# Banded attention behind a group norm: one division of the probabilities for each pair, and K kept behind all exponents

## The edit

VectorE's first half of the division no longer stands ahead of the addition of y: the whole pair's exponents are summed, inverted, multiplied and turned in four instructions behind it, with semaphores that count pairs and no longer halves. ScalarE keeps K of pair t+1 after the second half of the exponents of pair t. The last pair still goes in two halves.

```diff
@@ tensor
-                turned = pe.snap((t - 1).counts(2) + NONE_P)
+                turned = pe.snap((t - 1).counts() + NONE_P)
@@ scalar: exponent(pair, s)
-                    act.wait_ge(p_made, (pair - 1).over(1) * 2 + s + 1)
+                    act.wait_ge(p_made, (pair - 1).counts())
@@ scalar: step(t, b)
-                    keep_k(t + 1)
-                exponent(t, 1)
+                exponent(t, 1)
+                if exists(t + 1):
+                    keep_k(t + 1)
@@ vector
+            def divide(pair, count, blocks, e, p, cols):
+                sums = total[:, blocks]
+                dve.tensor_reduce(sums.rearrange("p (b n) -> p b n", n=BB), e, AX_X, ALU.add).then_inc(total_made, 1)
+                dve.wait_ge(total_made, count)
+                dve.reciprocal(sums, sums).then_inc(total_inverted, 1)
+                dve.wait_ge(total_inverted, count)
+                wide = sums.rearrange("p (b n) -> p b n", n=BB).unsqueeze(3).broadcast_to([P, e.shape[1], BB, KB])
+                dve.tensor_tensor(p, e, wide, ALU.mult).then_inc(p_made, 1)
+                dve.wait_ge(p_made, count)
+                dve.wait_ge(o_done, (pair - 1 + UNUSED).counts())
+                dve.transpose(probT[:, cols], prob[:, cols]).then_inc(p_turned, 1)
+
+            by_banks = prob[:].rearrange("p (b n k) -> p b n k", n=BB, k=KB)
+
+            def divide_exps(pair):
+                dve.wait_ge(exp_done, pair.counts(2))
+                divide(pair, pair.counts(), slice(0, NB), exps, by_banks, slice(0, NB * KB))
@@ vector: step(t, b)
                 gather(t)
-                divide_exps(t, 0)
                 take_nats(units[1:])
                 gather_rest(t)
                 if later(t - 1):
                     keep_y(t - 1)
-                divide_exps(t, 1)
+                divide_exps(t)
```

More of the change, by code:

```diff
@@ L631, in _ @@
             for s in range(TOGETHER):
-                weigh_v(Pair(LAST), 2 * LAST + s + 1 + NONE_P, (s,))
+                weigh_v(Pair(LAST), LAST + s + 1 + NONE_P, (s,))
             for s in range(TOGETHER):
@@ L674, in exponent @@
                     act.wait_ge(last_peak, s + 1)
-                    act.wait_ge(p_turned, (pair - 1).over(1) * 2 + s + 1 + NONE_P)
+                    act.wait_ge(p_turned, (pair - 1).counts() + NONE_P)
                     for n in range(HB * s, HB * (s + 1)):
@@ L1038, in keep_y @@
                     keep_y_row(pair, s)
-            def divide_exps(pair, s):
-                dve.wait_ge(exp_done, pair.over(1) * 2 + s + 1)
[L1042 to L1056, removed]
@@ new lines, in _, with divide_last @@
+            by_banks = prob[:].rearrange("p (b n k) -> p b n k", n=BB, k=KB)
+            def divide_exps(pair):
+                dve.wait_ge(exp_done, pair.counts(2))
+                divide(pair, pair.counts(), slice(0, NB), exps, by_banks, slice(0, NB * KB))
+            def divide_last(pair, s):
+                dve.wait_ge(exp_done, pair.over(1) * 2 + s + 1)
+                p = by_banks[:, HB // BB * s:HB // BB * (s + 1)]
+                divide(pair, pair.over(1) + s + 1, slice(HB * s, HB * (s + 1)), p, p, slice(HB * KB * s, HB * KB * (s + 1)))
@@ L1099, in last_step @@
                 mask_and_peak_by_rows(t)
-                divide_exps(t, 0)
+                divide_last(t, 0)
                 o_low(t - 1)
-                divide_exps(t, 1)
+                divide_last(t, 1)
                 keep_y(t - 1)
```

## The computation

```python
qkv = x2 @ w_in.T + b_in                     # x2: the normalised x as (256 rows, 256, 256)
q, k, v = (heads(t) for t in jnp.split(qkv, 3, axis=-1))
scores = jnp.einsum('bhid,bhjd->bhij', q, k) / jnp.sqrt(D)
scores = jnp.where(jnp.abs(i - j) <= 16, scores, -jnp.inf)
attn = jax.nn.softmax(scores, axis=-1)
out = jnp.einsum('bhij,bhjd->bhid', attn, v)
y = out.reshape(B * T, F, C) @ w_out.T + b_out
return x + y
```

## Where the time went without the edit

| What | Value |
|---|---|
| time, median of 3 (lowest to highest) | 1962.61 us (1962.4 to 1964.35) |
| the profiled execution: time, span | 1957.44 us, 1955.6 us |
| TensorE busy | 1922.8 us, 98% of the span |
| VectorE busy | 1702.5 us, 87% |
| ScalarE busy | 1077.1 us, 55% |
| GpSimd busy | 782.7 us, 40% |
| chain that ended last, TensorE's share | 94% |
| granted TensorE clock, mean of the span | 0.998 |
| swap of K, issue to landing (median) | 2.4 us |
| TensorE busy from 1050 to 1500 us | 450.0 of 450 us |

### One profiled run, no edit

The page is one execution under the profiler, slowest core; times in us unless marked ns, Lnnn a source line. Parts: engine busy times, 40 slices in busy tenths (PEclk is TensorE's granted clock), DMA queues, the critical chain, the costliest instruction groups (busy, mean ns, idle before and its releaser), DMA issues.

```text
span 1955.6 us, 100354 instructions
## 1 busy us (share of the span) xinstructions
PE 1922.8 (98%) x43220; PEld 1661.7 (85%) x43220; DVE 1702.5 (87%) x2630; ACT 1077.1 (55%) x2839; POOL 782.7 (40%) x519
## 2 busy tenths in 40 slices
PE   7889999999999999999999999999999999999999
PEld 7768888888888888888888888888888888888887
DVE  8979999999999999999988888888888888888887
ACT  0045555656565565656566565565656556565654
POOL 0034444344434434444444444434444443444432
PEclk9999999999999999999999999999999999999999
DMA  9968766666766667675565645555565555555553
GB/s 391 367 162 232 209 182 188 191 188 171 203 181 177 192 187 190 171 203 140 144 161 142 162 134 159 145 150 155 139 161 136 158 147 146 159 137 159 140 142 99
DMA packets 551737, 342.20 MB, mean 175 GB/s; under 512 B 284320, under 2 KB 547360, under 8 KB 547616
## 3 DMA queue, kind: packets, MB, share of 16 engines
q1 hardware_dynamic: 551712, 341.93, 62.5%
HBM read 203.43 MB, written 67.11 MB: 138 GB/s over the span
## 4 chain that ended last, share of the span: by engine, by line
PE 94%; DMA 2%; DVE 1%; ACT 1%; issue 1%; SPq 0%; POOL 0%; DVEq 0%; ACTq 0%
PE ring L446 82%; PE ps_o L446 11%; DMA stat_x<-in_x 2%; PE ring L457 2%; ACT ps_o L691 0%; DVE moments L841 0%; DVE x_turn L979 0%; DMA k_swap<-k_sb 0%; DVE oT L1017 0%; DVE folded L922 0%; SPq L360 0%; DVE prob L1051 0%; ACT prob L677 0%; DVE stat L934 0%; ACT w_hi L647 0%
## 5 line engine op out<-in xcount | busy, mean ns | idle before, releaser
L446 PE MATMUL ring<-xT,w_hi 128*128 128x512 f32 x3088 | 971.8, 396 | 1.0 <-ACT k_sb L660 0.7
L446 PEld LDWEIGHTS ring<-xT,w_hi 128*128 128x128 f32 x3088 | 561.1, 188 | 118.4 <-ACT k_sb L660 1.1
L446 PE MATMUL ring<-xT,w_lo 128*128 128x512 f32 x1544 | 607.0, 393 | 0.0
L691 ACT ACTIVATE ps_o<-score,peak 128x64 f32<-128x64 f32 x2032 | 505.0, 306 | 183.5 <-DVE oT L1017 177.4
L698 ACT ACTIVATE oT<-ps_o 128x1024 fp32r<-128x1024 f32 x127 | 130.7, 1029 | 576.0 <-PE ps_o L446 576.0
L772 POOL TENSOR_TENSOR res<-res,b_out 128x1024 f32<-128x1024 f32 x128 | 308.8, 2412 | 300.3 <-DMA res<-in_x 300.3
L785 POOL CAST xT<-x_turn 128x1024 fp32r<-128x1024 f32 x127 | 132.0, 1039 | 721.1 <-PE ring L446 713.9
L446 PE MATMUL ring<-wo_hi,oT 128*128 128x256 f32 x2064 | 374.7, 277 | 1.1 <-DVE oT L1017 0.6
L446 PEld LDWEIGHTS ring<-xT,w_lo 128*128 128x128 f32 x1544 | 289.9, 188 | 65.1
L446 PEld LDWEIGHTS ring<-wo_hi,oT 128*128 128x128 f32 x2064 | 321.0, 188 | 7.5 <-ACT q_sb L668 1.2
L787 POOL TENSOR_TENSOR xT<-x_turn,xT 128x1024 fp32r<-128x1024 f32 x127 | 303.1, 2387 | 10.2
(11 more groups left out here) (93 smaller groups left out, 1910.3 us busy)
## 6 DMA issues: line engine op xcount, KB each, us to landing
xr<-in_x SPq DMA_DIRECT2D x512, 128.0 KB, 3.1
res<-in_x SPq DMA_DIRECT2D x128, 512.0 KB, 4.0
out<-res SPq DMA_DIRECT2D x127, 512.0 KB, 3.1
k_swap<-k_sb SPq DMA_DIRECT2D x256, 144.0 KB, 2.4
stat_x<-in_x SPq DMA_DIRECT2D x32, 1024.0 KB, 7.3
nat_x<-in_x SPq DMA_DIRECT2D x32, 1024.0 KB, 6.1
q_swap<-q_sb SPq DMA_DIRECT2D x256, 128.0 KB, 2.4
w_in<-in_w_in_t SPq DMA_DIRECT2D x1, 768.0 KB, 7.5
```

The source lines that it names most:

```text
L446: return pe.matmul(o, l, r, start=start, stop=stop)
L691: last = act.activation(exps[:, n // BB, n % BB], score[:, n], ACT.Exp, bias=peak[:, n:n + 1], scale=-1.0)
```

## Expected

TensorE was taken to bound the kernel; links of 16.05 and 14.85 us alternate, so a pair takes 15.45 us, 1.17 more: 127 x 1.17 = 149 us, 2111 us. The prediction was 2108 us, range 2045 to 2135.

## On the chip

The edit cost 6.9% of the run time.

The changed kernel takes 2098.3 us, the median of four runs (2097.07 to 2099.45), against 1963.07 us before (1962.4 to 1964.35, four runs beside them): a ratio of 1.0686, 95% interval 1.0673 to 1.07. That is 135 us, or 135 / 127 = 1.07 us for each pair. The profiled execution has a span of 2095.0 us, 139.4 us more than before.

A forecast was written before the change was run, and what follows sets the result against it.

The forecast's parts named there:

- TensorE bounds the kernel, and work saved on VectorE gives nothing: In the steady part TensorE runs gapless, one pair each 14.28 us; VectorE's saving of about 0.5 us cannot shorten it.
- The later division alone makes TensorE wait 0.6 us a pair, 76 us: Before weighing V: the division behind y takes about 4.0 us, turned probabilities come at 1521.9, TensorE waits 0.6 us, 2038 us.
- K comes 14.65 us after the division's end: From the division's end through VectorE's work, all exponents, Q, K and its swap to the scores: 14.65 us.
- The two links alternate, so a pair takes 15.45 us: Division's end to weighing by late K, 16.05 us, alternates with weighing to next division's end, 14.85: 1.17 us more a pair.
- Q's later arrival at y's banks gives nearly the same period: Q, kept on ScalarE after all exponents, reaches y's banks later; this was to give nearly the 15.45 us period.
- The way to not slower, that both waits vanish in the slack: TensorE's waits for division and K vanish into a microsecond of slack, TensorE stays unbroken: 1962 us; chance of same 0.03.

## Afterwards

### Why the prediction was right, and the loop that it left out

The main cause of the 135 us is K, kept behind all exponents. With that move alone, and the division left as it was, the kernel took 2098.3 us, 139 us more than the kernel before beside it and as much as the whole change. With the division's change alone it took 2060.3 us, 101 us more. The two prices do not add: each part lengthens a loop of its own that runs from one pair to the next and passes TensorE, and the longest loop sets the pair, 15.1 us with the later division alone and 15.4 with the late K, for TensorE's own 14.28. So once K is late the later division costs nothing more, and taking back the late K alone gives back only 34 us (135 less 101).

- **TensorE bounds the kernel, and work saved on VectorE gives nothing: right.** VectorE's busy time fell by 91 us, from 1702.5 to 1611.8, or 0.71 us a pair where the prediction put about 0.5, and none of it came back in the time. The wide instructions cost as the prediction said, 1.22 to 1.25 us. The Trainium skill, in "VectorE: DVE Perf Modes", section "The TRN2 errata", gives (N + 151) / 0.96 ns for a float32 addition of two tensors; carried over to the product of the division, an estimate by it is 1224 ns for the one piece and 691 ns for a half, and the trace agrees (1225 and 691 ns).
- **The later division alone makes TensorE wait 0.6 us a pair, 76 us: the mechanism is right, the term too small.** With the division's change alone a pair took 15.08 us, 0.80 more than before, and the kernel 101 us more. The sum compared the turn's end with the start of the weighing and left out the step from one engine to the other, 0.14 us in the trace; the rest is the path from the weighing to the next turn's end, 14.94 us for 14.85.
- **K comes 14.65 us after the division's end: nearly right.** In the changed kernel it is 14.46 us (1504.66 to 1519.12). VectorE's part is shorter than forecast (3.41 us for 3.85, since the mask no longer waits for the scores, nor O's low part for ScalarE), K's swap longer (3.58 us from K's end to the scores for 3.2).
- **"The two links alternate, so a pair takes 15.45 us": this is in the trace, but it is not the whole account.** The links are the path from the division's end to the weighing by way of the late K, and the path from a weighing to the next division's end by way of y. In the changed kernel the chain that ended last takes both in turn, one division in two pairs: 15.86 and 14.91 us, 30.77 for two pairs or 15.39 for one, where 16.05 and 14.85 were forecast. Over 127 pairs that difference is 8 of the 10 us by which the forecast of 2108 was too high. What the prediction left out is a second loop, in which the division has no part: scores, weighing of V, O kept, O's low part, exponents, Q, exponents, K, swap, the next scores. It takes 15.4 us, so the late K costs the whole time without the late division. With the swap of K made for the first pair only, the kernel with the late K alone took 1967 us, 4 more than before, and the whole change 2058 us, 95 more, near the division's own price.
- **Which of these two loops binds in the changed kernel is not settled.** ScalarE has kept O at 1507.98 (1506.95 + 1.03) and VectorE, which comes from the division by way of the mask and the peaks, begins O's low part at 1508.07: the two paths meet within 0.1 us, and taking the swap away cuts both. The prediction checked no other loop than its own (and one through Q), and it was luck that the one it left out is no longer.
- **Q's later arrival at y's banks gives nearly the same period: not seen.** The first half of Q is kept at about 1527.2 (half of the 1.24 us from 1526.62), y begins at 1527.82, and TensorE's waits show none for Q in the steady part. How long the loop through Q is, no run shows.
- **The way to not slower, that both waits vanish in the slack: did not happen.** The turned probabilities had about a microsecond of slack (1520.27 to 1521.32) and were to come 1.6 us later. K moved behind 1.9 us of exponents, and 1.1 us of it came out in each pair, so its slack was about 0.8 us.

One link of K's loop was not tried: the exponents begin only when O's low part has been read (1.35 us after its start, in each pair). In the kernel's code they are written to the other columns of the PSUM banks from which O is read. The Trainium skill, "PSUM — Partial Sum Buffer", section "PSUM bank collisions raise a hardware error", says that two engines may not use one bank at once in the same partitions; no run here shows it. What the loop would be with the exponents in other banks stays open. Open too are the 4 us that the late K still cost without its swap.

### What to carry to other kernels

Where one engine is busy without a gap, list every loop that leads from it through the others and back to it, in the next turn or the one after, and sum each one: the longest sets the period, and an edit that is harmless in the busy shares can push one loop over it. Two edits that lengthen different loops do not add. The wait that the trace shows names only what came last, and the chain that ended last shows one of two loops of nearly the same length, so each edit has to be timed alone before either is blamed or kept. An order on an engine that is half idle is still an order: ahead of what another engine waits for, 1.9 us of exponents cost 1.1 us a pair here.

### What the runs showed of the hardware that was not expected

With the division's change alone, from the end of VectorE's turn to the first matmul that waited for it there passed 0.14 us (1511.48 to 1511.62); over 127 pairs such a step is 18 us. With the late K alone, from the end of ScalarE's keeping of K to the first matmul on the swapped K there passed 3.6 us (1514.88 + 1.25 = 1516.13 to 1519.70). The page of that profile gives 2.4 us for one transfer of K's swap from issue to landing (median), and the two transfers are issued one after the other by one queue, 0.6 us each. TensorE's idle microsecond in each pair came with no lower clock: the granted clock was 0.997 of full speed over the changed kernel's span and 0.998 before.
